# The causal mask of a Mamba-2 mixer: from a TensorE matmul to a VectorE product and a ScalarE clamp, with the input norm moved to ScalarE

### What is the reference?

```python
x = x + mixer(layernorm(x))        # x: 4 sequences of 512 tokens, 256 features
x = x + experts(layernorm(x))      # 8 routed experts (top 2) and 2 shared ones
# in the mixer, per chunk (the kernel takes 128 tokens as one chunk) and head:
seg = cs[..., :, None] - cs[..., None, :]         # differences of running sums of dt*A (all <= 0 below the diagonal)
L = exp(where(lower_triangle, seg, -inf))         # the causal mask
Y_diag = einsum('bclhn,bcshn,bhcls,bcshp->bclhp', C, B, L, x * dt)
```

### Which lines change?

The mask's matmul and its constants are gone; the differences of sums stand in the bank unmasked. ScalarE runs two operations for each half where it ran one: r = relu(-seg), then exp(-r). The product of B and C is multiplied by a lower-triangle matrix of ones on VectorE (`gbm`) and used in place of the unmasked one; ScalarE's copy of that bank takes only the transposed B. The input norm's multiply, one VectorE operation a chunk, becomes a ScalarE activation with scale and bias, whose bias (-mean times rstd) is one small VectorE operation a batch. In ScalarE's order the norm stands behind `second_turned` in chunk 0, ahead of `front_turned`; for the first batch behind the exp of A.

```diff
             def segments(b, c, half):
-                pe.wait_ge(exp_done, 2 * n + half)
-                pe.matmul(SEG[:], identr[:], laterr[:]...broadcast_to([P, 4, P]), start=True, stop=False)
+                pe.wait_ge(drop_ready, 2 * n + half)
                 pe.wait_ge(seg_step, 3 * b + 3)
-                pe.matmul(SEG[:], seg_row[:, c, :], seg_col[:, 4 * half:4 * half + 4, :], start=False, stop=True).then_inc(seg_ps, 1)
+                pe.matmul(SEG[:], seg_row[:, c, :], seg_col[:, 4 * half:4 * half + 4, :], start=True, stop=True).then_inc(seg_ps, 1)
...
             def decays(b, c, half):        # ScalarE
-                act.activation(seg_e[:, 4 * half:4 * half + 4, :], SEG[:]..., ACT.Exp).then_inc(exp_done, 1)
+                part = seg_e[:, 4 * half:4 * half + 4, :]
+                act.activation(part, SEG[:].rearrange("p (h l) -> p h l", h=4), ACT.Relu, scale=-1.0).then_inc(drop_ready, 1)
+                act.wait_ge(drop_ready, 2 * n + half + 1)
+                act.activation(part, part, ACT.Exp, scale=-1.0).then_inc(exp_done, 1)
...
             def products(b, c):            # ScalarE
-                act.wait_ge(mt_ready, n)
-                act.activation(gb[:], GBB[:, 0:2 * P], ACT.Copy).then_inc(gb_ready, 1)
+                act.wait_ge(s_ps, b * 3 + c)
+                act.activation(gb[:], GBB[:, P:2 * P], ACT.Copy).then_inc(gb_ready, 1)
...
             def scores(b, c):              # VectorE
+                dve.wait_ge(gb_ready, n + 1)
+                dve.tensor_tensor(gbm[:], GBB[:, 0:P], upto[:], ALU.mult).then_inc(gbm_ready, 1)
+                dve.wait_ge(gbm_ready, n + 1)
                 dve.wait_ge(exp_done, 2 * n + 2)
-                dve.wait_ge(gb_ready, n + 1)
-                dve.tensor_tensor(mt[:], seg_e[:], gb[:, 0:P]...broadcast_to([P, HEADS, P]), ALU.mult).then_inc(mt_ready, 1)
+                dve.tensor_tensor(mt[:], seg_e[:], gbm[:]...broadcast_to([P, HEADS, P]), ALU.mult).then_inc(mt_ready, 1)
...
+            def front_norm(b):             # ScalarE, new
+                act.wait_ge(shift1_ready, b + 1)
+                act.wait_ge(xt_ps, KT * b)
+                for c in range(CH):
+                    act.activation(xn[:, c, :], res[:, tile(b * CH + c), :]..., ACT.Identity, bias=shift1[:, c:c + 1],
+                                   scale=rstd1[:, c:c + 1]).then_inc(xn_ready, 1)
...
-            def front_norm(b):             # VectorE, gone
-                    dve.tensor_scalar(xn[:, c, :], res[:, tile(b * CH + c), :], mv1[:, c, 0:1], rstd1[:, c:c + 1],
-                                      ALU.subtract, ALU.mult).then_inc(xn_ready, 1)
+            def front_shift(b):            # VectorE, new
+                dve.scalar_tensor_tensor(shift1[:], mv1[:, :, 0], -1.0, rstd1[:], ALU.mult, ALU.mult).then_inc(shift1_ready, 1)
```

More of the change, by code:

```diff
@@ L41 @@
 FAR = 8192.0
-MASKED = -float(2 ** 100)
 def program(nc, u_in, w_in_d, conv_d, head_d, norm_d, w_out_d, router_d, experts_d, out_d):
@@ L86, in program @@
         zero = mb("zero", [P, DM])
-        later = mb("later", [P, P])
-        laterr = mb("laterr", [P, P], F32R)
-        identr = mb("identr", [P, P], F32R)
+        gbm = mb("gbm", [P, P])
         cell = mb("cell", [P, 4 * CH, HEADS])
@@ L114, in program @@
         rstd1 = mb("rstd1", [P, CH])
+        shift1 = mb("shift1", [P, CH])
         xn = mb("xn", [P, CH, DM])
@@ L127, in program @@
         mt = mb("mt", [P, HEADS, P])
-        gb = mb("gb", [P, 2 * P])
+        gb = mb("gb", [P, P])
         xd = mb("xd", [P, DI])
@@ L236, in program @@
             sem(n) for n in ("y_ps", "y1_ready", "y2_ready", "yg_ready", "ms_ready", "vary_ready", "rstdy_ready", "ygt_ps", "ygh_ready", "ygl_ready", "attn_ps"))
+        gbm_ready, shift1_ready, drop_ready = sem("gbm_ready"), sem("shift1_ready"), sem("drop_ready")
         cell_ready, table_ready, csh_ready, seg_step = (sem(n) for n in ("cell_ready", "table_ready", "csh_ready", "seg_step"))
@@ L387, in _ @@
             pool.memset(upto[:], 1.0).then_inc(const_built, 1)
-            pool.memset(later[:], 0.0).then_inc(const_built, 1)
             pool.memset(before[:], 1.0).then_inc(const_built, 1)
@@ L393, in _ @@
             pool.memset(ones[:], 1.0).then_inc(const_ready, 1)
-            pool.wait_ge(const_built, 6)
-            for m, keep, fill in ((ident, ALU.not_equal, 1.0), (upto, ALU.is_ge, 0.0), (later, ALU.is_ge, MASKED)):
+            pool.wait_ge(const_built, 5)
+            for m, keep, fill in ((ident, ALU.not_equal, 1.0), (upto, ALU.is_ge, 0.0)):
                 pool.affine_select(out=m[:], in_=m[:], compare_op=keep, fill=fill, base=0,
@@ L524, in _ @@
             act.activation(neg_a[:], a_log, ACT.Exp).then_inc(nega_ready, 1)
+            def front_norm(b):
+                act.wait_ge(shift1_ready, b + 1)
+                act.wait_ge(xt_ps, KT * b)
+                for c in range(CH):
+                    act.activation(xn[:, c, :], res[:, tile(b * CH + c), :].rearrange("p o d -> p (o d)"), ACT.Identity, bias=shift1[:, c:c + 1],
+                                   scale=rstd1[:, c:c + 1]).then_inc(xn_ready, 1)
             def front_turned(b):
@@ L584, in decays @@
                 act.wait_ge(mt_ready, n)
-                act.activation(seg_e[:, 4 * half:4 * half + 4, :], SEG[:].rearrange("p (h l) -> p h l", h=4), ACT.Exp).then_inc(exp_done, 1)
+                part = seg_e[:, 4 * half:4 * half + 4, :]
+                act.activation(part, SEG[:].rearrange("p (h l) -> p h l", h=4), ACT.Relu, scale=-1.0).then_inc(drop_ready, 1)
+                act.wait_ge(drop_ready, 2 * n + half + 1)
+                act.activation(part, part, ACT.Exp, scale=-1.0).then_inc(exp_done, 1)
             def products(b, c):
@@ L641, in mixer @@
                     if more and c == 0:
+                        front_norm(b + 1)
                         front_turned(b + 1)
@@ L661, in mixer @@
                         front_feature(b + 1, 2)
+            front_norm(0)
             front_turned(0)
@@ L795, in front_stats @@
                     dve.bn_aggr(mv1[:, c, :], st1[:, c, :]).then_inc(mv1_ready, 1)
-            def front_norm(b):
+            def front_shift(b):
                 dve.wait_ge(mv1_ready, b * CH + CH)
                 dve.wait_ge(rstd1_ready, b + 1)
-                dve.wait_ge(xt_ps, KT * b)
-                for c in range(CH):
-                    dve.tensor_scalar(xn[:, c, :], res[:, tile(b * CH + c), :], mv1[:, c, 0:1], rstd1[:, c:c + 1],
-                                      ALU.subtract, ALU.mult).then_inc(xn_ready, 1)
+                dve.wait_ge(xn_ready, CH * b)
+                dve.scalar_tensor_tensor(shift1[:], mv1[:, :, 0], -1.0, rstd1[:], ALU.mult, ALU.mult).then_inc(shift1_ready, 1)
             def front_low(b):
@@ L882, in scores @@
                 n = b * CH + c
+                dve.wait_ge(gb_ready, n + 1)
+                dve.tensor_tensor(gbm[:], GBB[:, 0:P], upto[:], ALU.mult).then_inc(gbm_ready, 1)
+                dve.wait_ge(gbm_ready, n + 1)
                 dve.wait_ge(exp_done, 2 * n + 2)
-                dve.wait_ge(gb_ready, n + 1)
-                dve.tensor_tensor(mt[:], seg_e[:], gb[:, 0:P].rearrange("p (o l) -> p o l", o=1).broadcast_to([P, HEADS, P]),
+                dve.tensor_tensor(mt[:], seg_e[:], gbm[:].rearrange("p (o l) -> p o l", o=1).broadcast_to([P, HEADS, P]),
                                   ALU.mult).then_inc(mt_ready, 1)
@@ L973, in mixer @@
                     if more and c == 0:
-                        front_norm(b + 1)
+                        front_shift(b + 1)
                     if nxt:
@@ L991, in _ @@
             front_stats(0)
-            dve.wait_ge(const_ready, 5)
-            dve.tensor_copy(identr[:], ident[:]).then_inc(diag_ready, 1)
-            dve.tensor_copy(laterr[:], later[:]).then_inc(diag_ready, 1)
+            dve.wait_ge(const_ready, 4)
             for q, (of_sum, of_high) in enumerate(((0.0, 1.0), (1.0, -1.0), (0.0, -1.0), (-1.0, 1.0))):
@@ L1005, in _ @@
             dve.tensor_copy(seg_row[0:P // 2], of_chunk[0:P // 2].rearrange("p (c o) -> p c o", o=1).broadcast_to([P // 2, CH, P])).then_inc(diag_ready, 1)
-            front_norm(0)
+            front_shift(0)
             dve.wait_ge(win_split, 2)
@@ L1340, in front_sums @@
                 pe.wait_ge(da_ready, 3 * b + 3)
-                pe.wait_ge(gb_ready, CH * b)
+                pe.wait_ge(gbm_ready, CH * b)
                 pe.matmul(GBB[:, 320:320 + P], da4[:], upto[:],
@@ L1349, in segments @@
                 n = b * CH + c
-                pe.wait_ge(exp_done, 2 * n + half)
-                pe.matmul(SEG[:], identr[:], laterr[:].rearrange("p (o l) -> p o l", o=1).broadcast_to([P, 4, P]), start=True, stop=False)
+                pe.wait_ge(drop_ready, 2 * n + half)
                 pe.wait_ge(seg_step, 3 * b + 3)
-                pe.matmul(SEG[:], seg_row[:, c, :], seg_col[:, 4 * half:4 * half + 4, :], start=False, stop=True).then_inc(seg_ps, 1)
```

(9 more changed lines are left out.)

### What did one profiled run look like?

How to read it: one execution, slowest core, us unless ns; L and a number is a source line. 1 busy time by engine, 2 the same in 40 slices (tenths; PEclk the granted TensorE clock), 3 DMA queues, 4 the chain that set the end, 5 groups by cost and what they waited for, 6 DMA issues and landing times.

```text
span 696.7 us, 12916 instructions
## 1 busy us (share of the span) xinstructions
PE 632.5 (91%) x3844; PEld 548.9 (79%) x3845; DVE 421.1 (60%) x847; ACT 326.5 (47%) x686; POOL 226.2 (32%) x243
## 2 busy tenths in 40 slices
PE   2868989988998878999997999989999999999992
PEld 2656877877887766788876888789999999999992
DVE  6657888878887747777655766554434334444430
ACT  3654683594486325226534654254344443344441
POOL 2015235224425520007840010134345343525431
PEclk9989999999999988999999999999999999999997
DMA  6200000000000006000798980332633637553221
GB/s 237 113 1 1 8 9 16 9 8 8 8 8 16 16 16 236 1 1 3 258 402 322 395 283 33 110 80 45 223 86 73 228 60 256 151 163 55 40 30 22
DMA packets 22704, 70.17 MB, mean 101 GB/s; under 512 B 4017, under 2 KB 15281, under 8 KB 20753
## 3 DMA queue, kind: packets, MB, share of 16 engines
q1 hardware_dynamic: 14160, 59.53, 22.7%
q0 software_dynamic: 8512, 10.26, 8.9%
HBM read 44.54 MB, written 25.24 MB: 100 GB/s over the span
## 4 chain that ended last, share of the span: by engine, by line
PE 72%; DVE 10%; ACT 6%; DMA 6%; issue 3%; DVEq 0%; POOL 0%; POOLq 0%; ACTq 0%; SPq 0%
PE bank L1291 18%; PE bank L1293 17%; PE bank L1292 17%; PE bank L1409 3%; PE bank L1615 3%; DMA whole<-experts_dram 2%; PE bank L1400 2%; DVE gate L1041 2%; DVE hl L1043 2%; DMA split_d<-ring 2%; PE bank L1392 2%; ACT hh L694 2%; PE bank L1384 2%; ACT xc L559 1%; PE bank L1351 1%
## 5 line engine op out<-in xcount | busy, mean ns | idle before, releaser
L502 POOL DMA_INDIRECT out_dram<-ry,slot_rows x39 | 61.8, 1584 | 109.3 <-ACT ry L757 78.2
L1291 PE MATMUL bank<-ring,xsh 128*128 x234 | 86.6, 370 | 1.9 <-DVE xsl L1236 1.8
L1293 PE MATMUL bank<-ring,xsl 128*128 x234 | 83.0, 355 | 0.0
L1292 PE MATMUL bank<-ring,xsh 128*128 x234 | 82.8, 354 | 0.0
L492 POOL DMA_INDIRECT pair<-xn_d,slot_token x39 | 38.3, 983 | 121.3 <-PE bank L1589 68.6
L741 ACT ACTIVATE rg<-bank 128x256 f32<-128x256 f32 (+1 forms) x117 | 40.9, 350 | 78.2 <-PE bank L1293 77.1
L1250 DVE TENSOR_TENSOR rh<-rg,bank 128x256 f32<-128x256 f32 (+1 forms) x117 | 44.1, 377 | 54.3 <-ACT rg L741 54.1
L1291 PE MATMUL bank<-x2h,ring 128*128 (+1 forms) x160 | 64.0, 400 | 1.9 <-DVE ring L1177 1.7
L1240 DVE TENSOR_TENSOR rhl<-bank,rhh 128x512 fp32r<-128x512 f32 x39 | 27.0, 692 | 62.0 <-ACT rhh L746 62.0
L1292 PE MATMUL bank<-x2l,ring 128*128 (+1 forms) x160 | 63.7, 398 | 0.0
L1293 PE MATMUL bank<-x2h,ring 128*128 (+1 forms) x160 | 63.4, 396 | 0.0
(11 more groups left out here) (250 smaller groups left out, 1696.5 us busy)
## 6 DMA issues: line engine op xcount, KB each, us to landing
whole<-experts_dram SPq DMA_DIRECT2D x9, 1920.0 KB, 8.8
split_d<-ring SPq DMA_DIRECT2D x16, 960.0 KB, 11.7
ring<-split_d SPq DMA_DIRECT2D x4, 3840.0 KB, 12.1
xn_d<-xn SPq DMA_DIRECT2D x16, 128.0 KB, 1.7
out_dram<-res SPq DMA_DIRECT2D x4, 512.0 KB, 9.5
ahead_of<-experts_dram SPq DMA_DIRECT2D x1, 1920.0 KB, 7.5
res<-u_dram SPq DMA_DIRECT2D x1, 1536.0 KB, 9.7
w_in_s<-w_in_dram SPq DMA_DIRECT2D x1, 1288.0 KB, 6.7
```

What stands on the lines that cost most here:

```text
L502: pool.indirect_dma_start(out_d, bass.IndirectOffsetOnAxis(ap=slot_rows[:, n:n + 1], axis=0), ry[:, n % 2, :], None, bounds_check=(TILES + ...
L1291: pe.matmul(out, ah, bh, start=start, stop=False)
L1292: pe.matmul(out, ah, bl, start=False, stop=False)
L1293: return pe.matmul(out, al, bh, start=False, stop=stop)
```

### How long did it take before?

| what | value |
|---|---|
| median of 3 runs | 703.57 us |
| the profiled execution's own time, and its span | 698.41 us, 696.7 us |
| TensorE matmul busy in the span | 632.5 us (91%) |
| VectorE busy in the span | 421.1 us (60%) |
| ScalarE busy in the span | 326.5 us (47%) |
| TensorE busy, 60 to 100 us / 100 to 140 us | 38.19 / 38.32 us of 40 |
| granted TensorE clock, 40 to 60 us / 60 to 100 us | 0.83 / 0.98 |

### What was predicted before the run?

The prediction took TensorE to bound the mixer and summed -8 (masks) + 3 (batch ends) + 1 (start) - 1 (first batch) to about -5 us, giving 698.8 us with a range of 694.5 to 703.5 us.

### Faster or slower?

Slower: a run takes 1.0% more time than it did.

The changed kernel took 707.08 us (median of 14 runs) against 701.51 us of the kernel before: the ratio is 1.0105 (95% interval 1.0081 to 1.013), about 7.4 us slower. TensorE's busy time in the span fell by 1.8 us to 630.7 us, ScalarE's rose from 326.5 to 350.1 us, and TensorE's mean granted clock is 0.963 where it was 0.973.

The account below looks back on a forecast made before the run.

Parts of the forecast that it names:

- the masks off TensorE: Mixer, chunks 0 to 2: 24 of 32 mask matmuls leave a full TensorE queue at 0.31 us each, about 8 us less.
- the clamp on ScalarE: Ahead of the silu: about 1 us lost at each of three batch ends, 3 us; start costs about 1 us more.
- Busy 38 of 40 us: Middle stretches of the mixer: TensorE is the bound, its idle time mostly in chunks 0 and 3 of each batch.
- The clock falling behind longer waits: Batch ends: TensorE idles long enough to lose clock, 3 us a batch, 707 us; slower by over 0.5% had chance 0.10.
- The norm costs 0.4 us a chunk on ScalarE: Chunk 0: the norm, 0.7 us a chunk on VectorE, takes 0.4 us on ScalarE; TensorE's wait stays about the same.
- 1 to 2 us are won in the first batch: First batch, where VectorE's chain of norm, scores and low parts decides: 1 to 2 us may be won.
- The masked product is hidden: VectorE: about 0.3 us a chunk, hidden because the scores are ready over 3 us ahead of the scan.

### Why was the prediction wrong?

The prediction said 698.8 us (694.5 to 703.5) and 0.10 for slower; the kernel took 707.08 us where it had taken 701.51, 1.05% slower (0.81 to 1.3%). Two terms of its sum failed: the masks off TensorE, put at 8 us and worth 2.3, and the clamp on ScalarE, put at 4 us and costing 7.8.

The main cause is the clamp on ScalarE, the second operation that each half's exp got. Put into the kernel before by itself, with the mask's matmul and the norm as they were, it was 1.11% slower (0.81 to 1.41%; medians 708.97 against 700.95 us), as much as the whole change. Taking the masks off TensorE by itself gained 0.33% (medians 697.47 against 700.95 us), and moving the norm by itself lost 0.34% (medians 703.61 against 700.11 us). In microseconds the three are +7.8, -2.3 and +2.4, 7.9 in sum where the change lost 7.4. The near fit is partly chance, as the parts do not simply add: taken out of the changed kernel, the clamp gave back only 4.0 us and left 0.48% of loss (702.54 us, 0.13 to 0.83%), with TensorE waiting up to 3.34 us for the norm. No run has the masked product on VectorE alone, so its price is not measured. Whether the norm's move costs anything on top of the clamp stays open: with the norm back on VectorE the changed kernel took 709.62 us, and the intervals of the two overlap.

Point by point:

- *TensorE is the bound in a full queue, so 24 masks at 0.31 us are 8 us.* This failed: with the masks left out and nothing in their place the kernel gained 2.3 us. Already 24 times 0.31 is 7.4. The 0.31 us is the distance from the mask's start to the next one's, but without the mask the matmul behind it takes 0.32 us to the next start instead of 0.23, and from the scan to the transposes of x behind it a mask is worth 2.24 - 2.02 = 0.22 us; 24 of those are 5.3 us. Of the 0.44 us that two masks are then worth, chunk 1 returned under 0.1 us in two batches, since TensorE waits there for VectorE instead: its next matmul starts 0.06 us behind the end of a dt step that comes as late as before. "Busy 38 of 40 us" sums modelled matmul times that overlap, and does not say that all of a removed matmul comes back.
- *ScalarE's clamp costs 1 us at each of three batch ends and 1 us at the start.* The mechanism was right, the place too narrow and the size too small: 4 us forecast, 7.8 measured by the clamp alone. At the batch ends the wait for the silu grew from 1.1 to 2.2 or 2.3 us in the changed kernel, and the first scan came 0.73 us later, both as forecast. Two parts were missed. In chunk 1 the clamp delays the copy of B behind it, the scores that wait for that copy, and the dt steps (the next batch's step sizes) that VectorE runs behind the scores. The scores start only 0.39 us later behind the scan, but this puts them 0.06 us behind a GpSimd product that they had started ahead of, and they last 2.07 us where they had lasted 1.45. So TensorE waits 1.0 us for dt in the second and third batch where it had not waited, and the chunk grew from 14.8 to 15.8 us. With the clamp taken out of the changed kernel in all chunks the scores started ahead of the product again and this wait was gone. With the clamp taken out only where the batch ends make their scores it stayed, and the median hardly moved (707.09 us, against 700.11 of the kernel before), though the one execution with a trace took 700.12 us. And the clock took its part, as told next.
- *The clock falling behind longer waits* was the prediction's way to the other side, at 3 us for each of three batch ends and 707 us in all, and it is part of what happened. After the change the clock fell behind all three batch ends and in the first batch's chunk 0 (granted 0.62 to 0.66 over those windows, a mix of 2.4 and 1.2 GHz); before, behind one batch end and one wait for the norm. The length of a wait does not settle it by itself: before, the clock fell behind the 1.06 us at the first end and not behind the 1.14 us at the second. At the second end eight matmuls took 2.07 us that had taken 1.15. From the end of the wait for the silu to the next scan the second and the last end took 7.14 and 6.76 us, 5.73 and 5.54 before; the first, whose clock had fallen before as well, took 6.98 us, 7.23 before. So by this estimate the clock cost some 1.2 to 1.4 us at two ends and not 3 us at three, and that the kernel landed at 707 us is luck: this way counted from 703.57 us, the median of three runs, where 14 give 701.51, and it did not have the wait for dt. The step that failed here is the chance given to it: batch ends that already waited 1.1 us, and one that already lost its clock, were read as having room. The Trainium skill, page "TensorE: Matmul & The Clock Gate", Part 1, says that "the default state is throttled, and activity releases the throttle"; the traces agree, with 1.15 us for the eight matmuls at a granted clock of 1.00 and 2.07 us for the same eight behind the longer wait, at 0.50.
- *The norm costs 0.4 us a chunk on ScalarE, and 1 to 2 us are won in the first batch.* It took 2.07 us for four, 0.52 us each, and the first batch's chunk 0 went from 10.48 to 12.81 us. What was missed is what the clamp does to it: behind the later scores the bias, one VectorE operation of 128x4, starts 0.14 us behind a GpSimd product and lasts 1.16 us, ScalarE and TensorE both wait for it, and the clock falls. With the clamp taken out of the changed kernel the bias started 0.17 us ahead of that product and lasted 0.15 us, the clock held, and the chunk took 9.25 us: the 1 to 2 us were there to win. The bias is not the whole of it: with the clamp in and the norm back on VectorE the chunk took 12.78 us. The later chunks 0 of the changed kernel took what they had or less.
- *The masked product is hidden.* Right as far as was seen: with the clamp out and the masked product in, TensorE waited for no scores and no dt, but in chunk 1 the scores started only 0.16 us ahead of the GpSimd product.

How much of the loss is wait and how much is clock can be read roughly from runs whose mean granted clock is 0.965 to 0.967: 700.5 to 702.6 us before (ten runs, those measured beside the experiments), 696.2 to 698.3 us without the masks (five), 707.6 to 708.5 us with the clamp alone (three), 704.2 to 705.4 us with the whole change (three). So at one clock the change loses some 3.5 us between the medians (705.4 against 701.9), and the rest goes along with the clock, whose median is 0.962 after and 0.967 to 0.970 before. The clock is partly itself a result of the waits, and some of these groups are small, so this is a rough split and not two causes.

### What carries over to other kernels?

A matmul taken off a busy TensorE returns at most the change in distance between its neighbours' starts (here 0.22 us and not 0.31), and only in chunks where no other engine's result comes last; look up the first wait that would take its place. An operation added to an engine that is busy half of the time has to be followed down that engine's order to everything behind it (here the copy, the scores and dt, and the silu), since work that is short of slack is delayed by it. The delay can grow on the way: here scores 0.39 us later lost their turn to a GpSimd product, and what stood behind them came 1.01 us later. Where TensorE's clock already falls behind some of its waits, price every longer wait with the matmuls behind it at the lower clock as well.

### What did the runs show of the hardware?

In these traces a VectorE operation with two inputs in SBUF that starts behind a GpSimd product waits for it. With the clamp taken out of the changed kernel, the bias of 128x4 started in the first batch while GpSimd was idle and lasted 0.15 us:

```profile
52.37 0.15 DVE L809 SCALAR_TENSOR_TENSOR shift<-mv,rstd 128x4 f32<-128x4 f32 x1
...
52.54 1.27 POOL L432 TENSOR_TENSOR yg<-y,zs 128x512 f32<-128x512 f32 x1 [0.81 <-DVE y L918]
```

In the changed kernel it lasted 1.16 us there, ending at 54.61 us, just behind the GpSimd product (54.58 us). In the kernel with the norm alone it lasted 1.00 us and again ended with the product beside it (167.22 and 167.20 us). The Trainium skill, page "SBUF — State Buffer", section "SBUF: two separate sides", calls the port pair that VectorE and GpSimd share an exclusive lock, held for the whole instruction, and counts a VectorE operation with two SBUF inputs among those that take it against a GpSimd operation that reads SBUF; these two traces agree, and so do the scores in chunk 1 (2.07 us behind the product, 1.45 us ahead of it). One case is too close to tell: at 169.38 us of the changed kernel the bias lasted 0.15 us beside a product whose span starts at 169.37 us.

The mean clock and the time of one and the same kernel go together: the 25 runs of the kernel before run from 0.973 and 697.2 us to 0.963 and 703.7 us.
